# A decoder layer built as one block: MoE batch by batch, with the end of attention beside its first half and the next layer's opening beside its second

## What was changed

- The four layers are written out instead of looped over. Each layer is one block, without a barrier between attention and MoE.
- MoE goes batch by batch: all experts for batch 0, then all for batch 1. Each expert's weights are loaded and split twice. Three slots hold split weights, and one PSUM pair takes the down products where there were two; the sum goes straight into x.
- Batch 0 is normalised, turned and routed for MoE within the attention steps of batch 1. The last denominators, output piece and return of attention, and the norm, turn and routing of batch 1, stand between the MoE parts of batch 0 (`PE_LATE`).
- The next layer's norm, projections, ropes and maxima of its first three pairs stand between the last MoE parts of batch 1 (`PE_NEXT`). For the first layer a block of its own does them.

```diff
+VISITS = [(b, e) for b in range(BATCH) for e in range(EXPERTS)]
+PE_LATE = {(0, 1): (("denominators", 31),), (1, 2): (("output", 3, 3),), (2, 1): (("return", 3),), (4, 2): (("turn", 1, 0), ("turn", 1, 1)),
+           (6, 0): (("router", 1),)}
+PE_NEXT = {(18, 1): (("norm", 2, 0), ("norm", 2, 1)), (19, 0): (("key", 4, 0),), (19, 1): (("query", 32),), (19, 2): (("value", 4, 0),),
+           (20, 1): (("query", 33),), (20, 2): (("value", 4, 1),), (21, 1): (("query", 34),),
+           (22, 1): (("coarse", 32, 0, 1),), (23, 0): (("coarse", 32, 1, 1),), (23, 1): (("coarse", 32, 2, 1),), (24, 0): (("coarse", 32, 3, 1),),
...
+           (28, 1): (("coarse", 34, 2, 1),), (29, 0): (("coarse", 34, 3, 1),), (30, 0): (("maxima", 34),)}
...
+def layer_block(nc, m, d, layer):
...
+        @block.vector
...
+            def weigh(n):
+                b, e = VISITS[n]
+                dve.wait_ge(m.s_down_unit, FCH * (n + 1))
+                if n:
+                    dve.wait_ge(m.s_weighed, TT * n)
+                for tt in range(TT):
+                    dve.scalar_tensor_tensor(m.x[:, b, tt, :], m.down_bank[:, tt * C:(tt + 1) * C], m.share[b][:, tt, e:e + 1],
+                                             m.x[:, b, tt, :], ALU.mult, ALU.add).then_inc(m.s_weighed, 1)
...
+            for i in range(PARTS_OF_MOE):
+                n, f = divmod(i, FCH)
+                coarse_next(i, 0)
+                gated(i)
+                if i == 2:
+                    vector_unit(dve, m, plan, place["return", 3])
+                if i == 3:
...
+                    squares(dve, m, group["moe1"], 1)
+                if i == 5:
+                    for half in range(2):
+                        split_rest(dve, m, plan, place["turn", 1, half])
+                if i == 7:
+                    picks[1].largest()
+                if not last:
+                    if i == 17:
+                        normal(dve, m, group["next"], 0)
+                    if 19 <= i < 22:
+                        cosines(dve, m, plan, ropes + i - 19)
...
+                coarse_next(i, 1)
+                if f == 0 and n:
+                    weigh(n - 1)
...
+        @block.scalar
...
+            for i in range(PARTS_OF_MOE):
+                silu(i)
+                if i == 0:
+                    scalar_unit(act, m, plan, place["denominators", LAYER_PAIRS - 1])
+                if i == 1:
+                    scalar_unit(act, m, plan, place["output", 3, OUTPUT_PIECES - 1])
+                if i == 3:
+                    root(act, m, group["moe1"], 1)
+                if i == 4:
+                    for half in range(2):
+                        scalar_unit(act, m, plan, place["turn", 1, half])
+                if i == 6:
+                    router_exponentials(act, m, 1)
...
+                if i == 17:
+                    root(act, m, group["next"], 0)
...
+        @block.tensor
...
+            for i in range(PARTS_OF_MOE):
+                gate(i)
+                if i == 0:
+                    mix(STEP_COUNT - 1)
+                beside(i, 0)
+                up(i)
+                beside(i, 1)
                 if i:
                     down(i - 1)
...
+                beside(i, 2)
+            down(PARTS_OF_MOE - 1)
...
-        m.gate_bank, m.up_bank = m.pair_bank[0:2]
-        m.down_bank = [m.pair_bank[3], m.pair_bank[2]]
+        m.down_bank, _, m.gate_bank, m.up_bank = m.pair_bank
...
-            with nc.Fori(0, LAYERS) as layer:
-                attention_block(nc, m, d, layer)
-                moe_block(nc, m, d, layer)
+            first_block(nc, m, d)
+            for layer in range(LAYERS):
+                layer_block(nc, m, d, layer)
```

More of the change, by code:

```diff
@@ L127, in weight_of @@
         return 0.3 + 1.1 * coarse_keys(unit) / HALF
-    return {"maxima": 0.4, "output": 2.0}.get(unit[0], 1.2)
+    return {"maxima": 0.4, "output": 2.0, "turn": 0.6, "router": 1.0}.get(unit[0], 1.2)
 def wanted():
@@ L190, in ready @@
             return all(n in placed and PARTS * s + part >= slot_of[n] + MAXIMA_SLOTS for n in coarse_units(unit[1]))
+        if unit[0] == "router":
+            return all(("turn", 0, half) in placed and s > placed["turn", 0, half] + 2 for half in range(2))
+        if unit[0] == "output":
+            return unit[1] < 3 or all(("denominators", unit[1] * SPAN_PAIRS + 2 * unit[2] + k) in placed for k in range(2))
         if unit[0] == "query" and PAIRS[unit[1]][0] or unit[0] in ("key", "value") and unit[1] >= 2:
-            return all(("norm", half) in placed for half in range(2))
+            return all(("norm", 1, half) in placed for half in range(2))
         return True
@@ L209, in schedule @@
             items.remove(item)
[L210 to L228, removed]
@@ L231, in ropes_at, with __init__, ordinal, count @@
[L231 to L243, removed]
+    assert not items, items
+    return at
+class Plan:
+    def __init__(self, units, banks_of):
+        self.units = units
+        self.place = {unit: n for n, unit in enumerate(units)}
+        self.ropes = [unit for unit in units if unit[0] in ("key", "query")]
+        self.banks, self.before, self.last = banks_of(units)
+    def ordinal(self, kind, n):
+        return sum(u[0] == kind for u in self.units[:n + 1])
+    def count(self, unit):
+        return self.ordinal(unit[0], self.place[unit]) if unit in self.place else 0
+    def rope_count(self, unit):
+        return self.ropes.index(unit) + 1 if unit in self.ropes else 0
+    def shifts_until(self, h):
+        slot = shift_slot(h)
+        return sum(u[0] == "maxima" and shift_slot(u[1]) == slot for u in self.units[:self.place["maxima", h] + 1]) if ("maxima", h) in self.place else 0
+    def norm_group(self, unit):
+        groups = [u[0:2] for u in self.units if u[0] in ("norm", "turn") and u[2] == 0]
+        return groups.index(unit[0:2])
@@ L244, in allot, with layer_banks @@
+def layer_banks(units):
+    used, held, banks, before, last = [6, 7, 5, 4, 2, 3], None, [], [], {}
+    late = {*late_units(), *next_units()}
+    for n, unit in enumerate(units):
+        allowed = LATE_BANKS if unit in late else UNIT_BANKS
+        if unit[0] == "output" and unit[1] == 3:
+            mine = [LATE_BANKS[1]]
+        elif unit[0] == "output" and unit[2]:
             mine = [held]
         else:
-            mine = [k for k in allowed if k != held][:2 if unit[0] == "coarse" else 1]
+            mine = [k for k in used if k in allowed and k != held][:2 if unit[0] == "coarse" else 1]
@@ L254, in allot, with first_banks, shift_slot, q_slot @@
         banks.append(mine)
[L255 to L272, removed]
+    last_of_main = {}
+    for n, unit in enumerate(units):
+        if unit not in late:
+            for i, k in enumerate(banks[n]):
+                last_of_main[k] = (n, i)
+    return banks, before, last_of_main
+def first_banks(units):
+    used, banks, before, last = list(range(8)), [], [], {}
+    for n, unit in enumerate(units):
+        mine = used[:2 if unit[0] == "coarse" else 1]
+        before.append([last.get(k) for k in mine])
+        for k in mine:
+            last[k] = (n, mine.index(k))
+            used.remove(k)
+            used.append(k)
+        banks.append(mine)
+    return banks, before, last
+def shift_slot(h):
+    return h % LAYER_PAIRS % SHIFTS
+def q_slot(h):
+    return h % LAYER_PAIRS % Q_RING
+def k_slot(kh):
+    return kh % (2 * BATCH) % K_RING
+UNITS_AT = schedule()
+MAIN_UNITS = [u for parts in UNITS_AT for units in parts for u in units]
+LAYER_PLAN = Plan(MAIN_UNITS + late_units() + next_units(), layer_banks)
+LAST_PLAN = Plan(MAIN_UNITS + late_units(), layer_banks)
+FIRST_PLAN = Plan(next_units(), first_banks)
+LAST_PROJECTION = max(n for n, u in enumerate(MAIN_UNITS) if u[0] in ("key", "query", "value"))
+def step_of(unit):
+    return next(s for s, parts in enumerate(UNITS_AT) if any(unit in units for units in parts))
+def units_at(s, part=None):
+    if not 0 <= s < STEP_COUNT:
+        return range(0)
+    start = sum(len(units) for parts in UNITS_AT[:s] for units in parts)
+    ends = [start]
+    for units in UNITS_AT[s]:
+        ends.append(ends[-1] + len(units))
+    return range(ends[0], ends[-1]) if part is None else range(ends[part], ends[part + 1])
+def ropes_at(s):
+    return [LAYER_PLAN.ropes.index(MAIN_UNITS[n]) for n in units_at(s) if MAIN_UNITS[n][0] in ("key", "query")]
 def key_half(h, kt):
@@ L343, in load_expert, with swap @@
     sp.dma_start(m.wd[:, i, :, :], d["wd"][layer, e].rearrange("(j p) c -> p j c", p=P)).then_inc(m.s_expert[i], 16)
-def attention_block(nc, m, d, layer):
-    scores, heads = m.pair_bank[0], m.bank[2]
+def swap(sp, m, r):
+    sp.wait_ge(m.s_raw, r + 1)
+    if r >= ROPES:
+        sp.wait_ge(m.s_rotated, r - ROPES + 1)
+    for i in range(4):
+        sp.dma_start(m.swapped[r % ROPES][32 * i:32 * i + 32, :],
+                     m.raw[r % ROPES][32 * (i ^ 1):32 * (i ^ 1) + 32, :]).then_inc(m.s_swap[r % ROPES], 16)
```

(182 more changed lines are left out.)

923 lines of the change are left out of this document (455 added, 468 removed).

## What the kernel has to compute

```python
for l in range(L):                       # L = 4, b = 2, s = 1024, H = 128
    res = x
    h = _rms(x, ln1_w[l])
    h = _attention(h, wq[l], wk[l], wv[l], wo[l], cos, sin, causal_bias)
    x = jnp.clip(res + h, -100.0, 100.0)
    res = x
    h = _rms(x, ln2_w[l])
    h = _moe(h, wr[l], wg[l], wu[l], wd[l])
    x = jnp.clip(res + h, -100.0, 100.0)

def _moe(x, wr, wg, wu, wd):
    probs = jax.nn.softmax(x @ wr, axis=-1)
    topv, topi = jax.lax.top_k(probs, K)
    topv = topv / jnp.sum(topv, axis=-1, keepdims=True)
    comb = jnp.sum(jax.nn.one_hot(topi, E, dtype=x.dtype) * topv[..., None], axis=-2)
    out = jnp.zeros_like(x)
    for e in range(E):
        h = jax.nn.silu(x @ wg[e]) * (x @ wu[e])
        out = out + comb[..., e:e + 1] * (h @ wd[e])
    return out
```

## Where the time went without the edit

| | before |
|---|---|
| median of 3 runs | 3561.41 us (3561.14 to 3568.0) |
| profiled execution, its own time / span | 3564.91 us / 3563.2 us |
| PE busy | 3037.0 us (85%), granted clock 0.935 |
| DVE busy | 2290.8 us (64%) |
| ACT busy | 1610.1 us (45%) |
| POOL busy | 1614.2 us (45%) |
| decoder | from about 505 us to the end, about 763 us a layer |

### Its profile

One profiled execution on the slowest core, in us unless ns is written; L12 is line 12 of the kernel. 1 busy time (PEld: TensorE's weight loads), 2 busy tenths in 40 slices (PEclk: granted clock), 3 DMA queues, 4 the chain that ended last, 5 costly groups with the idle time before them and its releaser, 6 DMA issues. The chain is left out here.

```text
span 3563.2 us, 52057 instructions
## 1 busy us (share of the span) xinstructions
PE 3037.0 (85%) x17704; PEld 1652.5 (46%) x17704; DVE 2290.8 (64%) x4614; ACT 1610.1 (45%) x2145; POOL 1614.2 (45%) x1678
## 2 busy tenths in 40 slices
PE   6777858999998968899979779899979688999898
PEld 2223223444446834444438634444458444444387
DVE  6426337877774557877755467867745577777554
ACT  3774954445452234455442244454522254554421
POOL 0000017677661037577650066776620275776500
PEclk9998979999998979999989989999989799999989
DMA  1000011001000020010000110010000210100001
GB/s 55 3 10 0 4 54 32 15 22 28 10 7 9 10 64 19 13 31 19 13 1 19 40 34 19 19 28 13 8 5 14 59 24 13 28 22 10 4 14 29
DMA packets 69189, 73.09 MB, mean 21 GB/s; under 512 B 16288, under 2 KB 46112, under 8 KB 68896
## 3 DMA queue, kind: packets, MB, share of 16 engines
q1 hardware_dynamic: 68896, 69.43, 7.7%
HBM read 23.76 MB, written 2.10 MB: 7 GB/s over the span
## 5 line engine op out<-in xcount | busy, mean ns | idle before, releaser
L630 ACT ACTIVATE probs<-banks 128x1024 f32<-128x1024 f32 (+1 forms) x512 | 496.6, 970 | 490.9 <-PE banks L785 482.1
L516 POOL TENSOR_TENSOR prob_sum<-prob_sum,probs 128x512 f32<-128x512 f32 (+3 forms) x640 | 674.7, 1054 | 26.3 <-POOL prob_sum L516 16.2
L461 DVE TENSOR_TENSOR prob_sum<-prob_sum,probs 128x512 f32<-128x512 f32 (+3 forms) x640 | 573.6, 897 | 76.7 <-POOL probs L504 40.6
L775 PE MATMUL banks<-query_room,key_room 64*128 64x512 f32 (+2 forms) x4608 | 579.2, 365 | 37.4 <-DMA shift<-maxrow 19.5
L805 PE MATMUL banks<-probs,values 128*64 128x512 f32 (+3 forms) x2560 | 500.8, 487 | 3.3 <-POOL probs L504 3.3
L775 PEld LDWEIGHTS banks<-query_room,key_room 64*128 64x128 f32 x4608 | 369.0, 188 | 264.2 <-issue 141.5
L492 POOL TENSOR_TENSOR swapped<-swapped,sin 128x512 f32<-128x512 f32 x160 | 222.7, 1392 | 469.7 <-DMA swapped<-raw 469.7
L993 PE MATMUL banks<-key_room,query_room 128*128 128x512 f32 x1536 | 402.6, 413 | 16.4 <-DVE key_room L871 13.6
L435 DVE TENSOR_REDUCE earlier<-banks 128x1 f32<-128x512 f32 x512 | 328.3, 682 | 122.7 <-PE banks L716 121.2
L716 PE MATMUL banks<-key_room,query_room 64*128 64x512 f32 (+3 forms) x1536 | 319.0, 412 | 76.3 <-ACT query_room L563 27.4
L523 POOL TENSOR_TENSOR mixed<-mixed,recip 128x512 f32<-128x512 f32 x128 | 171.2, 1337 | 441.4 <-ACT recip L588 441.4
(11 more groups left out here) (178 smaller groups left out, 3900.5 us busy)
## 6 DMA issues: line engine op xcount, KB each, us to landing
swapped<-raw SPq DMA_DIRECT2D x640, 64.0 KB, 2.0
wgu<-in_wg_dram SPq DMA_DIRECT2D x32, 128.0 KB, 3.0
wgu<-in_wu_dram SPq DMA_DIRECT2D x32, 128.0 KB, 3.1
wd<-in_wd_dram SPq DMA_DIRECT2D x32, 128.0 KB, 3.4
shift<-maxrow SPq DMA_DIRECT2D x256, 2.0 KB
wq<-in_wq_pairs_dram SPq DMA_DIRECT2D x4, 512.0 KB, 3.5
wo<-in_wo_pairs_dram SPq DMA_DIRECT2D x4, 512.0 KB, 4.6
mixed<-in_x_dram SPq DMA_DIRECT2D x2, 512.0 KB, 5.1
```

The lines of the kernel that those rows point to most:

```text
L461: dve.tensor_tensor(to, to, m.probs[s % PROBS][:, 0, column:column + HALF - q0], ALU.add).then_inc(m.s_add_v, 1)
L516: pool.tensor_tensor(to, to, m.probs[s % PROBS][:, 1, column:column + HALF - q0], ALU.add).then_inc(m.s_add_p, 1)
L630: act.activation(to[:, :, q0:HALF], scores[:, :].rearrange("p (k q) -> p k q", k=2)[:, :, q0:HALF], ACT.Exp, scale=1.0 / math.sqrt(HD)).th ...
L775: pe.matmul(scores[:, i * HALF + column:i * HALF + column + HALF - q0], stationary[rows, gp, t % 4 * P:(t % 4 + 1) * P], moving[rows, q0:H ...
```

## Forecast, written ahead of the run

Layers were taken as bound by TensorE in their bulk and by chains at both seams. From 3561 us, 96 and 60 came off for the seams and 18 was added for costs, giving 3423 us, range 3365 to 3500.

## On the chip

The kernel now needs 2.9% less time.

| | before | after |
|---|---|---|
| median | 3562.69 us (4 runs, 3561.14 to 3568.0) | 3460.72 us (4 runs, 3456.96 to 3461.26) |
| ratio | 1 | 0.9709, 95% interval 0.9692 to 0.9726 |
| span of the profiled execution | 3563.2 us | 3458.6 us |
| granted TensorE clock, mean | 0.935 | 0.956 |

A forecast was written before the change was run, and what follows sets the result against it.

The forecast's parts named there:

- The seam from attention to MoE: Stretch 1060 to 1120: about 30 us lost, 6 left for a shaky start; 24 us times four layers saves 96 us.
- The seam to the next layer: Stretch 1260 to 1300, before the next layer's first score: 20 us times three seams saves 60 us.
- block end, barrier and first steps: At the seam to the next layer: block's end, barrier and first steps' latency stay, some 10 us.
- The written-out loop: The layer loop, unrolled by the change: counted as zero.
- the work put into MoE: From 1260 to 1300: about 10 us of full-clock TensorE work in 40 us, going under the second batch's MoE.
- The new opening block: Before the first layer: its own barrier and three pairs' maxima unhidden cost about 10 us.
- Attention itself: Attention steps: what they gain for themselves, with maxima gone and routing in, counted as zero.
- MoE stalls: In MoE: single down bank, table loads and VectorE's order cost 2 us a layer, 8 us in all.

## Looking back

### Why the prediction was right, and which terms were off

The measured 3460.72 us lies in the forecast range of 3365 to 3500 us, and the sign and the mechanism held; the point of 3423 us was 38 us too low.

**Main cause.** The change fills the two seams of each layer, where TensorE idled on chains and worked at a low clock, with MoE products. With the next layer's opening taken out of MoE again, into a block of its own before each layer, the kernel took 3553.56 us, 93 more; with the end of attention in a row before MoE it took 3515.47 us, 55 more; with both undone, 3594.37 us, which is 1.01 of the kernel before. Of the 134 us lost with both undone, 34.5 are due to opening blocks at the three inner seams that are dearer than what the kernel before did there. So the overlaps are worth some 100 us, about the whole gain, and all else in the change comes out at about nothing: what it took off the seam from attention to MoE it paid back in attention.

**The seam from attention to MoE, forecast at 96 us.** By the landmarks of the traces the way from the last product with values to the first gate product shrank from about 31 us to -2.2 in each layer, and MoE grew by a net 3.5: 118 us in all over four layers. The size was 22 us too low. Not all of it is overlap. With the end of attention in a row before MoE the first gate product came after 26 us, but MoE was then 15.1 us a layer shorter, and the kernel lost 55 us: that is the overlap. The rest of the gain at this seam is work taken from it altogether: batch 0's norm, turn and routing, and three of four output pieces, now done within attention. The forecast took all of it for overlap.

**The seam to the next layer, forecast at 60 us.** The way from the last down product to the first score shrank from 38.4 to 4.2 us, and MoE grew by 17.4 us: 51 us over three seams against the kernel before, 9 less than forecast. I had left 10 us there for block end, barrier and first steps, and TensorE idles only 3.89. The written-out loop has a part in that: from the last clamp to the next block's first instruction it was 5.4 us with the loop and is 0.9 without, some 4.5 us at each of three seams, where the forecast counted zero. The end of the attention block, which stands inside the loop's body, cost the kernel before only 0.96 us, which points at the turn of the loop and not at the block end. No run tried the loop alone. What ate this surplus is the work put into MoE: it was taken as 10 us at full clock, and MoE grew by 17.4.

**The new opening block, forecast at 10 us.** The first score of the first layer starts 17.5 us later (15 to 20 in the other kernels with such a block, though they do the same up to there). The block does three pairs' projections, ropes and maxima in a row and has an end of its own, where the kernel before did what the first pair needs. How the 17.5 us split between these was not measured.

**Attention itself, "counted as zero".** This is the term that was most wrong: four layers' attention steps take 47.4 us more than before. The first steps won time, about 8 us in the second layer; that the maxima of three pairs are there at the start is the likely reason. Then more was lost, in two places above all. The routing of batch 0 is 21 small VectorE operations. The last eleven hold VectorE from 1022.19 to 1027.93, the maxima come behind them, and TensorE waits 7.0 us. With these eleven moved behind MoE's first gated product the kernel took 3436.97 us, 24 less than the changed kernel. Attention is then still about 6 us a layer longer than before the change. The second place is the last four steps: three output pieces of 1.98 us on TensorE stand there, where the kernel before did them after attention, and the steps take 5.6 us longer. That is work moved from the seam and no waste: before, all four pieces stood at the seam and took 9.23 us there. The forecast set the routing against the maxima that go; it priced neither the output pieces nor the routing's place in an in-order queue.

**MoE stalls, forecast at 2 us a layer.** The single down bank and the doubled loads cost nothing that shows: mid MoE TensorE is busy 20.00 of 20 us as before. But one placement cost 7.2 us a layer. The turn of batch 1 was put after the fifth part, although its result is wanted in the seventeenth, and it was waiting for a norm behind table loads, a Silu, a gated product and a weighing. With the turn two parts later, and the norm and its root one, the kernel took 3427.86 us, 33 less, and MoE was 9.0 to 9.3 us a layer shorter. That is more than the wait of 7.2. Behind the wait TensorE's granted clock was 0.50 from 1129 to 1133: the turn took 1.94 us instead of 1.06, and the next three pairs of matmuls 2.61 us from start to start instead of some 1.4, which is 2.1 us more.

With both moves the kernel took 3401.86 us, 2 us from the sum of the two gains. So the miss of 38 us is smaller than two waits that each had a simple mend. The total came out inside the range partly because errors offset: the first seam gave 22 us more than forecast, the second 9 less, the opening block cost 7 more and attention 47 more. The forecast 8 us of stalls in MoE are in none of these; the two seams' figures are net of them.

**The clock.** The mean grant rose from 0.935 to 0.956. From 1080 to 1120 us it was 0.72 and 0.68 in the two stretches of 20 us and became 1.00; 0.5 is the level of 1.2 GHz and 1.00 that of 2.4 GHz, and a value between is a stretch with both. How much of the gain is clock and how much is idle time no run separates. As an estimate, the 17704 matmuls took 29 us less busy time (3008.2 against 3037.0), which would leave some 73 of the 102 us to idle time. An output product of four matmuls took 3.75 us in the row where TensorE had idled before it, and 1.96 us beside MoE. The Trainium skill, TensorE: Matmul & The Clock Gate, section HAM oscillation, describes a clock that falls after idle stretches and costs the work that follows; the trace agrees in kind.

### What to carry to other kernels

Work to fill a seam should come from the neighbouring stage that is bound by another resource, and be placed in every engine's queue with slack: look up when the result is wanted and when its chain can be ready, and put the consumer one part later than the latest estimate. A block of small operations on an in-order engine can cost the critical engine about its whole length if a critical operation stands behind it (here 5.7 us of operations and a wait of 7.0), so price insertions on the queue they enter and not on the engine they are for. When an overlap pays less than its sum, ask each stage for its one longest wait before doubting the idea. And when a run undoes a part of a change, check that the part it puts back costs what it cost before: here it was 34.5 us dearer.

### What the runs showed of the hardware that was not expected

- A small VectorE operation with two SBUF inputs (128x64) took 0.22 us alone and 1.06, 1.23 and 1.30 us when GpSimd's 128x512 addition was running; each ended 0.08 us after GpSimd's. That made the eleven routing operations about 2.9 us longer. The Trainium skill, SBUF — State Buffer, section Who interferes with whom, says that a VectorE instruction with two SBUF inputs contends with a GpSimd one that reads SBUF, and that the second to issue waits for the first to end. The trace agrees, to the end times.
- After a Silu, the pair Ln and Exp had a table load before each (1.28 us each), and a third load before the next Silu. Where the chain ran before the first Silu, behind an explicit load of the set with both, Ln (0.30 us) and Exp (0.21 us) followed each other with no load. The Trainium skill, ScalarE: Activation LUTs, section Table sets: the hidden batching unit, counts one load for Ln then Exp; that holds here only in the second case.
- A block's end (a barrier of all engines and the clearing of semaphores) took 0.9 us from the last clamp to the next block's first instruction in written-out layers, and 5.4 us at the turn of the hardware loop. A block end inside that loop's body took 0.96 us.
